# Two self-attentions rebuilt for four heads at a time, and the order of work in a gated linear attention

### What does this kernel compute?

```python
# level 0: gated linear attention, 16 heads of 64, one step per token
S_K_gated = gate_outer * S_K
C_QV_prev = aC_t[..., None] * C_QV
k_t_C = jnp.einsum('bhk,bhkv->bhv', k_t, C_QV_prev)
G = aK_t[..., None] * G + k_t[..., :, None] * k_t_C[..., None, :]
S_K = S_K_gated + k_t[..., :, None] * k_t[..., None, :]
C_QV = C_QV_prev + q_t[..., :, None] * v_t[..., None, :]
S_C = jnp.einsum('bhij,bhjv->bhiv', S_K, C_QV)
o_t = jnp.einsum('bhk,bhkv->bhv', q_t, S_C - G)
# level 1: 16 heads of 8, causal, queries and keys scaled per head
probs = jax.nn.softmax(jnp.where(mask, scores, -jnp.inf), axis=-1)
out = jnp.einsum('bhnm,bhmd->bhnd', probs, v)
# level 2: 16 heads of 8, rotary queries and keys, no mask
weights = jax.nn.softmax(scores, axis=-1)
out = jnp.einsum('bhls,bshd->blhd', weights, v).reshape(B, L, D_MODEL)
```

### What was edited?

Both self-attentions call a new `token_attention`. It takes four heads and 512 queries as one unit: tiles of four heads follow each other, each head in its own 32 rows for the scores and its own 32 columns of the output bank for the values. Queries and keys are held as f16 in high and low parts, gathered by DMA into 24 rows per head, with two rows more for minus the maxima. Under the mask, columns that lie wholly behind it are not computed. Maxima of two heads share one reduction of up to 1024 columns. Sums and outputs are handled once per unit. Extra matmuls without use for the result (`stream_rows`) run ahead of maxima and units. In the gated attention the next chunk's queries and keys are projected while C and G are updated, S is transposed in banks 6 and 7, and S is updated after the next chunk's first product.

```diff
+def token_attention(env, tag, scale, tok, w_out, causal):
...
+    nc, d, G, RK, A = env.nc, 8, 4, 24, 4
+    e = d + 1
+    CW = 2 * BANK
+    U = 2 * A
+    RB, NP_ = 3, 16
+    LAG, O_STEP, T_STEP, B_STEP, Y_STEP, LEAD = 4, 8, 10, 12, 15, 16
+    tiles, start = [], []
+    for u in range(U):
+        hf = u % 2
+        start.append(len(tiles))
+        for kt in range(4 * (hf + 1) if causal else NT):
+            for g in range(G):
+                tiles.append((u, kt, g, max(0, kt - 4 * hf) * P if causal else 0))
+    start.append(len(tiles))
+    n_exp = len(tiles)
+    def turns(u):
+        out = []
+        for qt in range(4 * (u % 2), 4 * (u % 2) + 4):
+            last = (qt + 1) * P if causal else S
+            out += [(qt, g, o, min(BANK, last - o)) for g in (0, 2) for o in range(0, last, BANK)]
+        return out
+    ends = [0]
+    for u in range(U):
+        ends.append(ends[-1] + len(turns(u)) + (u > 0))
+    n_stream = ends[-1] + 1
...
+    def due(k):
+        p = k + LEAD
+        for u in range(U - 1):
+            if p < start[u + 1]:
+                return ends[u + 1] + (ends[u + 2] - ends[u + 1]) * (p - start[u]) // (start[u + 1] - start[u])
+        return n_stream
...
+        ring_a = ph.ps("ring_a", [P, 2, CW])
+        ring_b = ph.ps("ring_b", [P, RB, BANK])
+        oacc = ph.ps("oacc", [P, BANK])
...
+                def gather(a, into):
+                    for g in range(G):
+                        rows = slice((4 * a + g) * d, (4 * a + g + 1) * d)
+                        for r, (q, k) in enumerate(((qh, kh), (ql, kh), (qh, kl))):
+                            at = 32 * g + r * d
+                            if 'q' in into:
+                                eng.dma_start(qa[at:at + d, a, :], q[rows, :]).then_inc(gathered[a], 16)
+                            if 'k' in into:
+                                eng.dma_start(ka[at:at + d, a, :], k[rows, :]).then_inc(gathered[a], 16)
+                eng.wait_ge(a_free, 2)
+                gather(0, 'k')
+                for u in range(U):
+                    a, hf = divmod(u, 2)
+                    eng.wait_ge(rows_ready, u + 1)
+                    for g in range(G):
+                        at = 32 * g + RK
+                        to = qa[at:at + 2, a, hf * BANK:(hf + 1) * BANK].rearrange("p (t c) -> p t c", c=P)
+                        eng.dma_start(to, m_rows[8 * g:8 * g + 8, u % 2, :]).then_inc(placed[u], 16)
+                    if hf == 0 and a + 1 < A:
+                        gather(a + 1, 'qk')
...
+                make(eng.memset(ka[:, :, :], 1.0))
+                eng.sem_inc(ones_made, 1)
+                make(eng.tensor_copy(ident16[:, :], env.ident[:, :]))
...
+                def stream_rows(bank, n):
+                    for _ in range(n):
+                        eng.matmul(bank, kh[:, 0:P], kh[:, 0:BANK], start=True, stop=True)
...
+                def maxima():
+                    for u in range(U):
+                        a, hf = divmod(u, 2)
+                        if hf == 0:
+                            eng.wait_ge(gathered[a], 16 * 6 * G)
+                        for i, (qt, g0, o, x) in enumerate(turns(u)):
+                            slot = take()
+                            stream_rows(slot[:, 0:BANK], 3 if u == 0 else 1)
+                            masked = causal and o + x == (qt + 1) * P
+                            for b in range(2):
+                                r = slice(32 * (g0 + b), 32 * (g0 + b) + RK)
+                                mm = eng.matmul(slot[:, b * BANK:b * BANK + x], qa[r, a, qt * P:(qt + 1) * P],
+                                                ka[r, a, o:o + x], start=True, stop=not masked)
+                            if masked:
+                                for b in range(2):
+                                    at = b * BANK + x
+                                    mm = eng.matmul(slot[:, at - P:at], ident_bf[:, :], mask_q[:, :],
+                                                    start=False, stop=True)
+                            mm.then_inc(a_full, 1)
+                            yield
...
+                    def scores(k):
+                        u, kt, g, c = tiles[k]
+                        a, hf = divmod(u, 2)
+                        r = slice(32 * g, 32 * g + RK + 2)
+                        if k >= RB:
+                            eng.wait_ge(e_ready, k - RB + 1)
+                        if k == start[u]:
+                            stream_rows(ring_b[:, k % RB, :], 14 if u == 0 else 4)
+                            eng.wait_ge(placed[u], 16 * G)
+                        masked = causal and kt >= 4 * hf
+                        mm = eng.matmul(ring_b[:, k % RB, c:], ka[r, a, kt * P:(kt + 1) * P],
+                                        qa[r, a, hf * BANK + c:(hf + 1) * BANK], start=True, stop=not masked)
+                        if masked:
+                            mm = eng.matmul(ring_b[:, k % RB, c:c + P], ident_bf[:, :], mask_k[:, :], start=False, stop=True)
+                        mm.then_inc(s_full, 1)
+                    def values(k):
+                        u, kt = tiles[k][:2]
...
+                        eng.wait_ge(e_ready, k + G)
+                        for j in range(k, k + G):
+                            _, _, g, c = tiles[j]
+                            eng.matmul(oacc[32 * g:32 * g + e, c:], V[:, kt, 4 * (u // 2) + g, :], PR[:, j % NP_, c:],
+                                       start=kt == 0, stop=j + G >= start[u + 1]).then_inc(p_free, 1)
+                    def turn_sums(u):
+                        eng.wait_ge(o_ready, u + 1)
+                        slot = take()
+                        for tt in range(4):
+                            mm = eng.matmul(slot[:, tt * G:(tt + 1) * G], OT[:, u % 2, tt * P:(tt + 1) * P], pick[:, :],
+                                            start=True, stop=True)
+                        mm.then_inc(a_full, 1)
+                    def spread(u):
+                        eng.wait_ge(rec_ready, u + 1)
+                        slot = take()
+                        for tt in range(4):
+                            mm = eng.matmul(slot[:, tt * P:(tt + 1) * P],
+                                            rec_wide[:, tt, :, :].rearrange("p g r -> p (g r)"), env.ident[:, :],
+                                            start=True, stop=True)
+                        mm.then_inc(a_full, 1)
+                    def output(u):
+                        eng.wait_ge(on_ready, u + 1)
+                        slot = take()
+                        for tt in range(4):
+                            mm = eng.matmul(slot[:, tt * P:(tt + 1) * P], ON[:, u % 2, tt * P:(tt + 1) * P], wo[:, u // 2, :],
+                                            start=True, stop=True)
+                        mm.then_inc(a_full, 1)
...
+                        i = k - start[u]
+                        scores(k)
...
+                        if i == T_STEP and u > 0:
+                            turn_sums(u - 1)
+                        if i == B_STEP and u > 0:
+                            spread(u - 1)
+                        if i == Y_STEP and u > 0:
+                            output(u - 1)
...
+                eng.wait_ge(hi_ready, 2)
+                eng.wait_ge(a_free, 1)
+                stream_rows(ring_a[:, 0, 0:BANK], 24)
+                eng.wait_ge(const, 1)
+                eng.wait_ge(loaded, 16)
+                weave(maxima(), exps())
...
+                            slot = full()
+                            s3 = slot.rearrange("p (b c) -> p b c", b=2)[:, :, 0:x]
+                            to = mx[:, u % 2, o // BANK, g0:g0 + 2, qt % 4]
+                            eng.tensor_reduce(to, s3, AX.X, ALU.max).then_inc(a_free, 1)
...
+                def invert_sums(u):
+                    slot = full()
+                    eng.reciprocal(rec[:, :, :], slot[:, 0:4 * G].rearrange("p (t g) -> p t g", g=G)).then_inc(a_free, 1)
+                    eng.wait_ge(a_free, uses)
+                    eng.tensor_copy(rec_wide[:, :, :, :],
+                                    rec[:, :, :].unsqueeze(3).to_broadcast([P, 4, G, 32])).then_inc(rec_ready, 1)
+                def normalise(u):
+                    slot = full()
+                    eng.wait_ge(o_ready, u + 1)
+                    if u >= 2:
+                        eng.wait_ge(y_done, u - 1)
+                    eng.tensor_tensor(ON[:, u % 2, :], OT[:, u % 2, :], slot[:, 0:BANK], ALU.mult).then_inc(on_ready, 1)
+                    eng.wait_ge(on_ready, u + 1)
+                    eng.sem_inc(a_free, 1)
+                def add_y(u):
+                    slot = full()
+                    x = env.X[:, 4 * (u % 2):4 * (u % 2) + 4, :]
+                    eng.tensor_tensor(x, x, slot[:, 0:BANK].rearrange("p (t c) -> p t c", c=D), ALU.add).then_inc(y_done, 1)
+                    eng.wait_ge(y_done, u + 1)
+                    eng.sem_inc(a_free, 1)
...
```

(109 more changed lines are left out.)

197 lines of the change are left out of this document (added).

### Where does the old version spend its time?

One profiled execution on the slowest core, in us unless ns is written; L12 is line 12 of the kernel. 1 busy time (PEld: TensorE's weight loads), 2 busy tenths in 40 slices (PEclk: granted clock), 3 DMA queues, 4 the chain that ended last, 5 costly groups with the idle time before them and its releaser, 6 DMA issues. The chain is left out here.

```text
span 8984.4 us, 114843 instructions
## 1 busy us (share of the span) xinstructions
PE 7603.8 (85%) x39241; PEld 3316.8 (37%) x39241; DVE 5676.6 (63%) x9129; ACT 3545.5 (39%) x6078; POOL 3108.3 (35%) x2738
## 2 busy tenths in 40 slices
PE   7999899999678889999688799999999955677655
PEld 6777322222242234443322244334444321222344
DVE  3444688887445566665466566666666655988754
ACT  2222377777323334444233244444444421222311
POOL 1000000000000058888100388888888942000000
PEclk8878799999789999999899899999999976788856
DMA  1000000000000010110000110110110000000000
GB/s 31 1 1 1 15 8 8 8 8 4 30 1 0 2 50 14 40 39 1 16 0 0 26 39 28 40 39 14 40 39 28 12 10 3 1 1 0 1 2 11
DMA packets 59902, 137.14 MB, mean 15 GB/s; under 512 B 15339, under 2 KB 30195, under 8 KB 54804
## 3 DMA queue, kind: packets, MB, share of 16 engines
q1 hardware_dynamic: 59398, 130.72, 5.7%
HBM read 77.50 MB, written 33.95 MB: 12 GB/s over the span
## 5 line engine op out<-in xcount | busy, mean ns | idle before, releaser
L1041 POOL TENSOR_TENSOR l2x_acc<-l2x_acc,l2x_PR 128x512 f32<-128x512 f32 (+1 forms) x1440 | 1836.0, 1308 | 250.4 <-ACT l2x_PR L1276 245.8
L1276 ACT ACTIVATE l2x_PR<-l2x_ring_b 128x512 f32<-128x512 f32 x1632 | 910.6, 598 | 1028.7 <-PE l2x_ring_b L1148 1020.8
L1360 DVE TENSOR_REDUCE l2x_mx<-l2x_ring_a 128x1 f32<-128x1024 f32 x768 | 907.0, 1219 | 350.7 <-PE l2x_ring_a L1107 336.2
L1733 ACT ACTIVATE l0xs_PR<-l0xs_ring_b 128x512 f32<-128x512 f32 x1632 | 883.8, 601 | 431.7 <-PE l0xs_ring_b L1648 425.0
L1765 DVE TENSOR_REDUCE l0xs_mx<-l0xs_ring_a 128x1 f32<-128x1024 f32 x768 | 904.8, 1220 | 233.0 <-PE l0xs_ring_a L1619 227.1
L1041 POOL TENSOR_TENSOR l1x_acc<-l1x_acc,l1x_PR 128x512 f32<-128x512 f32 x720 | 917.1, 1307 | 122.9 <-ACT l1x_PR L1276 120.7
L1159 PE MATMUL l2x_oacc<-l2x_PR,l2x_V 128*64 128x512 f32 x3264 | 779.7, 603 | 0.0
L1276 ACT ACTIVATE l1x_PR<-l1x_ring_b 128x512 f32<-128x512 f32 x816 | 453.5, 598 | 539.3 <-PE l1x_ring_b L1148 535.1
L1148 PE MATMUL l2x_ring_b<-l2x_qb,l2x_kb_ones 66*128 66x512 f16 x1632 | 621.8, 381 | 0.0
L1147 PE MATMUL l2x_ring_b<-l2x_qa,l2x_ka 128*128 128x512 f16 x1632 | 620.8, 380 | 0.4 <-ACT l2x_PR L1276 0.4
L2015 POOL COPY l0f_w_s<-l0f_w_all 128x768 f32 x17 | 14.0, 822 | 1626.0 <-DMA l0f_w_all<-in_l0f_w 1383.8
(11 more groups left out here) (799 smaller groups left out, 13005.3 us busy)
## 6 DMA issues: line engine op xcount, KB each, us to landing
l2x_ka<-l2x_k_parts SPq DMA_DIRECT2D x28, 816.0 KB, 8.4
l2x_k_parts<-l2x_stage SPq DMA_DIRECT2D x84, 256.0 KB, 2.3
l2x_kb_ones<-l2x_k_parts SPq DMA_DIRECT2D x14, 816.0 KB, 13.3
l1x_ka<-l1x_k_parts SPq DMA_DIRECT2D x12, 816.0 KB, 8.2
l1x_k_parts<-l1x_stage SPq DMA_DIRECT2D x36, 256.0 KB, 2.3
l0f_w_all<-in_l0f_w SPq DMA_DIRECT2D x1, 6528.0 KB, 18.2
l1x_kb_ones<-l1x_k_parts SPq DMA_DIRECT2D x6, 816.0 KB, 13.1
l1x_ka<-l1x_stage SPq DMA_DIRECT2D x24, 128.0 KB
```

The source lines that it names most:

```text
L1041: eng.tensor_tensor(to, to, pr, ALU.add).then_inc(summed, 1)
L1276: eng.activation(PR[:, k % NP_, :], ring_b[:, k % RB, :], ACT.Exp, scale=scale).then_inc(e_ready, 1)
L1360: eng.tensor_reduce(m[:, tt, c:c + 1], slot[:, :], AX.X, ALU.max).then_inc(a_free, 1)
L1733: eng.activation(PR[:, k % NP_, :], ring_b[:, k % RB, :], ACT.Exp, scale=scale).then_inc(e_ready, 1)
```

### How fast was the old version?

| what | value |
|---|---|
| median of three runs | 8907.22 us (8895.48 to 8921.74) |
| profiled execution, its own time | 8986.15 us |
| span of that profile | 8984.4 us |
| TensorE busy | 7603.8 us (85%) |
| VectorE busy | 5676.6 us (63%) |
| ScalarE busy | 3545.5 us (39%) |
| GpSimd busy | 3108.3 us (35%) |
| gated attention (l0a), from the first to the last state update | 71 to 928 us |
| 8-wide cross-attention (l0xs), values | 1058 to 2321 us |
| causal self-attention (l1a), first constants to last copy of the values' sums | 2654 to 3114 us |
| self-attention without mask (l2a), the same | 4455 to 5003 us |

### What happened to the run time?

The edit saved 5.3% of the run time.

The changed kernel takes 8442.6 us (median of 4 runs, 8421.02 to 8448.29) against 8910.31 us before: a ratio of 0.9472, with an interval of 0.9449 to 0.9494. It is 467.7 us faster where 605 were forecast, and the time lies above the range of 8240 to 8365 us.

A forecast was written before the change was run, and what follows sets the result against it. The prediction took TensorE as the limit in both self-attentions. Gains of 303 us without mask, 290 us in the causal stage and 12 us in the gated attention make 605 us, giving 8302 us, range 8240 to 8365.

The forecast's parts named there:

- 303 us forecast: Self-attention without mask: about 248 us after the change against some 551 of its 560 us, a gain of 303 us.
- The step that priced its body: Self-attention without mask: 256 tiles at 0.775 us are 198 us, plus 30 us for sums, their spreading and outputs.
- the 0.775 us of the eight-wide cross-attention: Rate per tile for both self-attentions, from the cross-attention's 1632 tiles in 1265 us with maxima, scores and exponentials woven alike.
- the 20 us for gathers, constants and first maxima: Self-attention without mask: 20 us added to tiles and sums for gathers, constants and the first maxima.
- 290 us forecast: Causal self-attention: 172 us after the change against some 462 of its 485 us, a gain of 290 us.
- 112 us for tiles and 60 us for masks, idle matmuls and outputs: Causal self-attention: 144 full tiles, 112 us; masks, extra streams that are not shortened, and outputs about 60 us more.
- the step that turned cut columns into saved time: Causal self-attention: a quarter of the columns of 192 tiles is cut, so they count as 144 full ones, 112 us.
- The forecast that VectorE would become nearly as tight as TensorE: Both self-attentions: VectorE, at 1.22 us a maximum of 1024 columns, becomes nearly as tight, so stages shrink little further.
- 12 us forecast: Gated attention: projections move under the updates of C and G; 0.8 us a chunk gained, 12 us over 15 chunks.
- The row that it read: Gated attention: profile rows showing 3.76 us of query and key projections between the state update and the next products.
- The forecast of faster: Whole kernel: faster with chance 0.98, within 0.3% 0.01, slower 0.01.
- Its rival, four groups that run one after another: Self-attentions: groups run in turn at 1.0 us a tile, units also stall on gathers and maxima; about 8930 us, slower 0.01.

### Why the direction was right and the size was not

**The main cause.** The kernel is 468 us faster mainly because both self-attentions now run four heads side by side: the new self-attentions alone, with the gated attention as before, took 8510.36 us against 8910.52, 400 us of the gain. TensorE had bounded both stages (468 of 560 us busy in the one without mask), and the product with the values, two passes of 594 ns for every tile and nine of 128 columns used, was its largest part; it fell from 257.3 to 79.9 us. In the causal stage it fell from 191.6 us to 63.1 us in a run that computed all masked columns, as the kernel before did. The two passes of scores in the stage without mask fell from 185.7 to 129.3 us, and 82 us of idle matmuls were added. The new order in the gated attention alone brought 76 us more. The packing was not run apart from the rest of the new routine, so its own share of the 400 us is read from these busy times and not from a run; the cutting of masked columns was shown to be worth nothing (below).

The Trainium skill, "TensorEngine Tiling (Array Packing)", section "Theoretical Speedup", gives up to four times for a dimension of at most 32. The trace agrees at the full clock: four packed tiles take 1.05 us, 0.26 us a tile, where one took 1.0 us. At the lower of the two clock levels the same group takes 1.90 us; both from the timeline of the stage without mask after the change:

```profile
4283.42 1.05 PE L2079 MATMUL l2a_oacc<-l2a_PR,l2a_V 128*9 128x512 f32 x8
...
4410.55 1.90 PE L2079 MATMUL l2a_oacc<-l2a_PR,l2a_V 128*9 128x512 f32 x8
```

**The stage without mask: 303 us forecast, 242 found.** The step that priced its body, 256 tiles at the 0.775 us of the eight-wide cross-attention and 30 us for sums and outputs, came to 228 us; the body took 238.8. That it came so near is partly luck: the price came from a stage at a clock of 0.98, this stretch ran at 0.86, and without the idle matmuls ahead of the maxima it took 245.8 us at 0.72. The mis-sized term is the 20 us for gathers, constants and first maxima. From the first constant to the first product with the values the stage takes 61.6 us, and 9 us more after the last one. The timeline of its front, TensorE and then ScalarE:

```profile
4165.82 1.44 PE L2017 MATMUL l2a_ring_a<-l2a_kh 128*128 128x512 f16 x3 [6.81 <-DMA l2a_ka<-l2a_kl]
...
4199.61 5.43 PE L2017 MATMUL l2a_ring_b<-l2a_kh 128*128 128x512 f16 x14
```

```profile
4205.40 5.11 ACT L2173 ACTIVATE l2a_PR<-l2a_ring_b 128x512 f32<-128x512 f32 x9 [40.46 <-PE l2a_ring_b L2063]
```

TensorE waits for the gathers until 17 us after the first constant (4148.8), then runs 24 steps before any exponential, 34 us: the first unit's 16 maxima, the transpose that brings them into rows, and 7 maxima of the next unit. It streams 14 idle matmuls for 5.4 us. ScalarE sits 40.46 us idle. The weaving was in the diff: the first unit's maxima and nearly half of the next unit's stand ahead of the first exponential; 23 maxima at 1.22 us are 28 us alone, more than the whole term.

**The causal stage: 290 us forecast, 156 found.** Its sum was 112 us for tiles and 60 us for masks, idle matmuls and outputs, 172 us in all, with no term for what stands ahead of the first product with the values; that front took 60.3 us. If it is given the 20 us of the other stage out of the 172, it was short by 40 us, and the body was forecast at 152 us where 240.6 us were measured. These 89 us are the step that turned cut columns into saved time at a clock near full, 192 tiles counted as 144. TensorE is busy 97% of that stretch, at a granted clock of 0.68, which makes an estimated 164 us at the full clock (0.68 of 240.6): the amount of work was about right, its price was not. With all columns put back the stretch took 247.6 us at 0.84 and the kernel 8439.14 us, so cutting a quarter of the tiles' columns bought nothing measurable. The same trade showed in three more runs: 192 idle matmuls added, 240.0 us at 0.95; 96 added, 234.3 us at 0.85; the ones ahead of the maxima removed, 234.7 us at 0.60. Length times clock runs from 141 to 228 us, the length only from 234 to 248. In the four of these kernels with the columns cut, TensorE's busy time without the idle matmuls is 214 us at 0.60, 188 at 0.68, 153 at 0.85 and 130 at 0.95: the same work got faster in step with the clock, and the idle matmuls took up what it freed. The rate of 0.775 us was taken from a stage with a granted clock of 0.98 and carried to one that had not got it. The forecast that VectorE would become nearly as tight as TensorE missed too: it was busy 85 of these 240.6 us, and 140 of 238.8 in the stage without mask.

**The gated attention: 12 us forecast, 76 found.** The prediction counted 0.8 us a chunk, with nothing for a wait of TensorE. The row that it read stands in a chunk at the lower clock (granted 0.50 from 156.4 to 160.1 us), in which the output projection ended at 160.1 us, after C and G were done, so that TensorE did not wait for them:

```profile
156.46 3.67 PE L3788 MATMUL l0a_ps<-l0a_oT,l0a_wo 128*128 128x64 f32 x16
...
158.10 1.40 DVE L3925 TENSOR_TENSOR l0a_G<-l0a_Gd,l0a_ps 64x512 f32<-64x512 f32 x2
```

In a chunk at the full clock the output projection takes 2.00 us. TensorE is through earlier and waits 3.28 us for VectorE, which must finish the next gates' logarithms before it updates C and G; behind that wait its clock is 0.55 for a while. Moving the projections into the wait takes 5.6 us from the chain from output projection to next transposes, and the chunks go from 48.8 to 43.0 us. With the wait filled by idle matmuls and the chain left as it was, chunks took 47.3 us at a clock of 1.00: of the 5.8 us, 1.5 are the clock behind the wait and 4.3 the shorter chain. The filling as a whole made the kernel 1.0084 times as long, because later chunks fell to the lower clock and took up to 72 us.

**The sum.** Too much by 134 us in the causal stage (290 against 156) and by 61 us in the other, too little by 64 us in the gated attention: 131 of the 137 us by which 605 us of forecast gain exceed 468. It is luck that the miss is no larger: the gain in the gated attention, which the prediction did not see, hides 64 of the 195 us that were missing in the self-attentions.

**The other side.** The forecast of faster held. Its rival, four groups that run one after another, did not occur: the packed product shows 0.26 us a tile at the full clock.

**What stays open.** No run gave the causal stage its own work at a high clock without added matmuls, so it is not shown that 164 us could be reached. Why the clock falls there with less work for TensorE, and in the gated attention with more, was not found, nor why the whole length hardly depends on either.

### What carries over to other kernels?

A rate taken from another stage is worth only as much as that stage's clock: put the granted clock beside it, and where TensorE bounds the stage, expect that work taken out may come back as a lower clock. Count what stands ahead of the first tile of a woven loop (gathers, the first unit's maxima, lead) as a term of its own, from the loop's schedule. Read a chain of waits at the clock at which most of the stage runs; a slow chunk hides waits for the other engines.

### What did the runs show of the hardware that was not expected?

In the causal stage the granted clock rose with the idle work given to TensorE (0.60, 0.68, 0.85, 0.95) and the length stayed within 234 to 241 us. In the gated attention it went the other way: with 14 idle matmuls more a chunk the clock was 0.76 between 360 and 700 us, where it was 0.94 in a run of the same order without them and 0.82 in the profile of before, and every other chunk took 71 us instead of 48. The Trainium skill, "TensorE: Matmul & The Clock Gate", section "Why this matters for your kernels", advises to avoid idle stretches between bursts of matmuls so that the clock stays up. The gated attention agrees at first: behind the wait of 3.28 us the granted clock was 0.55, and with the wait filled it was 1.00 from 108 to 250 us and a chunk took 47.3 us instead of 48.8. From then on it doesn't agree, as the slow chunks came with the wait filled, and the causal stage had 0.68 while busy 97% of the time. The measurements decide here.

The old gated attention also varied from one execution to the next: five slow chunks of about 65.7 us in one profile, none in another, with the same order of work. A gain of 148 us read between two single traces was 76 us in the timed runs.
